# A last attention pipelined over batches: projections and power two ahead, head rows one ahead, output products one behind

**Profile.** The page is one execution under the profiler, slowest core; times in us unless marked ns, Lnnn a source line. Parts: engine busy times, 40 slices in busy tenths (PEclk is TensorE's granted clock), DMA queues, the critical chain, the costliest instruction groups (busy, mean ns, idle before and its releaser), DMA issues.

```text
span 1358.4 us, 57588 instructions
## 1 busy us (share of the span) xinstructions
PE 1026.0 (76%) x19697; PEld 784.2 (58%) x19697; DVE 1033.6 (76%) x5528; ACT 852.6 (63%) x4511; POOL 543.2 (40%) x1488
## 2 busy tenths in 40 slices
PE   2888888879777777777777777777776687777776
PEld 1444444434466666666666666666666466666665
DVE  1788888873499999999999999999994356666664
ACT  1688888771376766666666666666663155555554
POOL 2456666642144444444444434343432133333331
PEclk9999999998855555555555555555555567777776
DMA  8000000000000000000000000000000000000000
GB/s 304 9 1 2 2 2 2 2 2 0 1 2 0 0 0 0 0 0 0 0 0 0 0 0 0 0 0 0 0 0 1 0 8 7 6 8 8 8 8 12
DMA packets 10850, 13.42 MB, mean 10 GB/s; under 512 B 6036, under 2 KB 8728, under 8 KB 10648
## 3 DMA queue, kind: packets, MB, share of 16 engines
q1 hardware_dynamic: 10792, 12.67, 2.7%
HBM read 10.57 MB, written 2.10 MB: 9 GB/s over the span
## 4 chain that ended last, share of the span: by engine, by line
DVE 42%; PE 23%; ACT 13%; issue 13%; POOL 7%; DMA 1%; DVEq 1%; SPq 1%; POOLq 0%; ACTq 0%
DVE bank L1179 7%; DVE stage_base L1179 6%; POOL qk_rstd L1083 6%; DVE linear L1179 5%; DVE cubic L1179 5%; PE bank L458 5%; PE bank L522 3%; ACT q_squared L800 3%; DVE tanh_lo L1208 3%; DVE negmax L1123 3%; ACT tanh_hi L798 2%; DVE h_tile L1179 2%; ACT probs_t L729 2%; PE bank L437 2%; PE bank L637 2%
## 5 line engine op out<-in xcount | busy, mean ns | idle before, releaser
L539 PE MATMUL bank<-tanh_hi,coupling_parts 128*128 128x16 f16 x6144 | 247.2, 175 | 146.4 <-ACT tanh_hi L798 146.4
L539 PEld LDWEIGHTS bank<-tanh_hi,coupling_parts 128*128 128x128 bf16 x6144 | 203.3, 105 | 172.8 <-ACT tanh_hi L798 172.7
L553 PE MATMUL bank<-h_split,w_hh_parts 128*128 128x16 f16 x4608 | 205.6, 175 | 37.1 <-POOL h_split L1014 37.0
L1123 DVE TENSOR_REDUCE negmax<-bank 128x2 f32<-128x512 f32 x256 | 170.4, 688 | 59.7 <-PE bank L437 58.7
L553 PEld LDWEIGHTS bank<-h_split,w_hh_parts 128*128 128x128 bf16 x4608 | 176.0, 104 | 49.4 <-POOL h_split L1014 45.8
L798 ACT ACTIVATE tanh_hi<-bank 128x32 f16<-128x32 f32 x512 | 97.9, 191 | 147.5 <-DVE bank L1179 147.5
L729 ACT ACTIVATE probs_t<-bank 128x512 f32<-128x512 f32 x256 | 148.9, 601 | 16.0 <-PE bank L442 15.0
L555 PE MATMUL bank<-h_split,w_hh 128*128 128x16 f16 x1536 | 154.1, 174 | 0.0
L545 PE MATMUL bank<-tanh_lo,coupling 128*128 128x16 f16 x2048 | 135.3, 177 | 0.0
L1179 DVE SCALAR_TENSOR_TENSOR bank<-bank,stage_base 128x32 f32<-128x32 f32 x512 | 102.1, 199 | 35.6 <-PE bank L545 11.0
L1083 POOL TENSOR_TENSOR qk_rstd<-qk_mean,minus_half 128x32 f32<-128x32 f32 x16 | 86.8, 5426 | 96.1 <-DVE qk_mean L1337 96.1
(11 more groups left out here) (167 smaller groups left out, 2786.8 us busy)
## 6 DMA issues: line engine op xcount, KB each, us to landing
mask_rows<-in_cond_rows_dram SPq DMA_DIRECT2D x4, 512.0 KB, 7.5
SEQ<-in_x_seq_dram SPq DMA_DIRECT2D x1, 2048.0 KB, 14.8
out_dram<-out_sb SPq DMA_DIRECT2D x16, 128.0 KB, 1.7
GI<-in_x_cbn_dram SPq DMA_DIRECT2D x3, 512.0 KB, 7.6
w_hh_sb<-in_w_hh_dram SPq DMA_DIRECT2D x1, 768.0 KB
w_ih_sb<-in_w_ih_dram SPq DMA_DIRECT2D x1, 768.0 KB
w_qkv_sb<-in_w_qkv_dram SPq DMA_DIRECT2D x1, 768.0 KB
GI<-in_x_cbn_dram SPq DMA_DIRECT2D x2, 256.0 KB, 4.1
```

The lines of the kernel that those rows point to most:

```text
L539: mm(bank[s % 2][:, m * B:(m + 1) * B], coupling_parts[:, part, k, m * 128:(m + 1) * 128], tanh_hi[:, s % 2, k * B:(k + 1) * B], start=(pa ...
L553: mm(dst, w_hh_parts[:, part, k, columns], h_split[:, k, 0], start=(first and k == 0 and part == 0), stop=False, skip_group_check=True)
L1123: nc.vector.tensor_reduce(negmax0[:, u % 2, :, j], bank[i % 3][:].rearrange("p (c k) -> p c k", c=KC), AXIS_X, ALU.max, negate=True).then_ ...
```

**Timings so far.**

| what | before |
|---|---|
| median of 3 runs | 1376.27 us (1366.52 to 1377.29) |
| profiled execution: its own time | 1360.22 us |
| profiled execution: span | 1358.4 us |
| granted TensorE clock, mean of the span | 0.684 |
| busy PE / PEld | 1026.0 us (76%) / 784.2 us (58%) |
| busy DVE / ACT / POOL | 1033.6 (76%) / 852.6 (63%) / 543.2 us (40%) |

**Task.**

```python
# x: (16, 128, 256), emb: (16, 1, 256), 16 heads of width d = 16
def _rms_norm(x, g):
    return x * rsqrt(mean(x * x, axis=-1) + EPS) * g

def _L3_cond_ref(x, emb, W_emb, b_emb, g_norm, W_qkv, g_q, g_k, W_out):
    scale, shift = split(emb @ W_emb + b_emb, 2)
    xn = _rms_norm(x, g_norm) * (1.0 + scale) + shift
    q, k, v = heads(xn @ W_qkv)            # each (b, h, n, d)
    q = _rms_norm(q, g_q)                  # over the 16 columns of a head
    k = _rms_norm(k, g_k)
    attn = softmax(q @ k.T * d ** (-0.5))  # per batch and head
    o = merge_heads(attn @ v)
    return o + o @ W_out

x = x + _L0(x, cond); x = x + _L1(cond, x); x = x + _L2(cond, cond, x)
x = x + _L3_cond_ref(x, cond[:, None, :], ...)
```

**Modification.** The projection of q and k is parted from that of v and goes, with squares, means, gain and power, to batch b + 2 within body b; v's projection too, and its copy to batch b + 1 in the next body, into one of two buffers. Head rows of b + 1 stand between the second and third probability transposes, in banks 5 and 3. Output rows and final product of batch b - 1 stand in body b, all in bank 7. The output buffer lies on an older buffer, and two bodies form one turn of the loop. The diff is cut to its core; left out are the new bank numbers and the buffer index in the copies.

```diff
+HEAD_ROW_BANK = (5, 3)
...
-        v3_parts = sb("v3_parts", [128, 2, HEADS, V3], FP16)
+        v3_parts = sb("v3_parts", [128, 2, 2, HEADS, V3], FP16)
...
-        out_sb = sb("out_sb", [128, N])
+        out_sb = v_batch[:, 0].rearrange("p c h d -> p (c h d)")[:, 0:N]
...
-            body(0)
-            with nc.Fori(0, B - 2, engines=(engine_type,)) as u:
-                body(u + 1)
-            body(B - 1)
-
-        def has_next(b):
-            return not (isinstance(b, int) and b == B - 1)
+            body(0, 0)
+            with nc.Fori(0, (B - 4) // 2, engines=(engine_type,)) as u:
+                body(u * 2 + 1, 1)
+                body(u * 2 + 2, 0)
+            for b in range(B - 3, B):
+                body(b, b % 2)
+
+        def is_batch(b):
+            return not isinstance(b, int) or 0 <= b < B
...
-                def l3_project(b):
+                def l3_project_qk(b):
                     pe.wait_ge(xn_ready, b + 1)
+                    at_least(pe, qk_g_ready, b)
+                    for k in range(KC):
+                        i = mm(bank[1][:], xn[:, k], w_qkv_sb[:, k, 0:2 * N], start=(k == 0), stop=(k == KC - 1), skip_group_check=True)
+                    i.then_inc(qkv3_ready, 1)
+
+                def l3_project_v(b):
                     at_least(pe, v3_copied, b)
                     for k in range(KC):
-                        mm(bank[1][:], xn[:, k], w_qkv_sb[:, k, 0:2 * N], start=(k == 0), stop=(k == KC - 1), skip_group_check=True)
-                    for k in range(KC):
                         i = mm(bank[0][:, 0:N], xn[:, k], w_qkv_sb[:, k, 2 * N:], start=(k == 0), stop=(k == KC - 1), skip_group_check=True)
-                    i.then_inc(qkv3_ready, 1)
+                    i.then_inc(v3_projected, 1)
 
                 def l3_head_rows(b):
                     pe.wait_ge(qk3_ready, b + 1)
-                    at_least(pe, q3_copied, b)
-                    at_least(pe, k3_copied, b)
                     for w in range(2):
+                        at_least(pe, probs3_ready, (b - 1) * GROUPS + 2 + w)
                         for g in range(GROUPS):
-                            i = nc.tensor.transpose(bank[2 + w][:, g * T:(g + 1) * T], qk_pad[:, w, 4 * g:4 * g + 4].rearrange("p h d -> p (h d)"), identity[:])
+                            i = nc.tensor.transpose(bank[HEAD_ROW_BANK[w]][:, g * T:(g + 1) * T], qk_pad[:, w, 4 * g:4 * g + 4].rearrange("p h d -> p (h d)"), identity[:])
                         i.then_inc(head_rows_transposed, 1)
 
...
-                    if g == 0:
-                        at_least(pe, out_ready, b)
...
-                def l3_values(b, g):
+                def l3_values(b, p, g):
                     pe.wait_ge(probs3_t_lo_ready, b * GROUPS + g + 1)
                     if g == 0:
                         pe.wait_ge(v3_copied, b + 1)
-                        at_least(pe, o_ready, b)
+                        at_least(pe, out_ready, b)
                     for j in range(4):
                         h = 4 * j + g
                         for part in range(2):
                             for w in range(2):
-                                i = mm(bank[7][:, h * V3:(h + 1) * V3], probs3_t[:, g % 2, part, j], v3_parts[:, w, h], start=(h == 0 and part == 0 and w == 0), stop=(part == 1 and w == 1), skip_group_check=True)
+                                i = mm(bank[7][:, h * V3:(h + 1) * V3], probs3_t[:, g % 2, part, j], v3_parts[:, p, w, h], start=(h == 0 and part == 0 and w == 0), stop=(part == 1 and w == 1), skip_group_check=True)
                     i.then_inc(outputs3_ready, 1)
 
-                def l3_pe_body(b):
+                def l3_output_rows(b):
+                    pe.wait_ge(o_ready, b + 1)
+                    for k in range(KC):
+                        i = nc.tensor.transpose(bank[7][:, k * 128:(k + 1) * 128], o_sb[:, k * 128:(k + 1) * 128], identity[:])
+                    i.then_inc(o_transposed, 1)
+
+                def l3_final(b):
+                    pe.wait_ge(x3_taken, b + 1)
+                    pe.wait_ge(o_t_ready, b + 1)
+                    for k in range(KC):
+                        mm(bank[7][:, k * 128:(k + 1) * 128], x3_b[:, k], identity[:], start=(k == 0), stop=False, skip_group_check=True)
+                    for k in range(KC):
+                        i = mm(bank[7][:, 0:N], o_t[:, k], w_out_sb[:, k], start=False, stop=(k == KC - 1), skip_group_check=True)
+                    i.then_inc(final_ready, 1)
+
+                def l3_pe_body(b, p):
                     pe.wait_ge(q3_copied, b + 1)
                     pe.wait_ge(k3_copied, b + 1)
                     l3_scores(b, 0)
                     l3_scores(b, 1)
                     l3_scores(b, 2)
-                    if has_next(b):
-                        l3_project(b + 1)
+                    if is_batch(b - 1):
+                        l3_output_rows(b - 1)
+                    if is_batch(b + 2):
+                        l3_project_qk(b + 2)
                     l3_scores(b, 3)
                     l3_transposes(b, 0)
+                    if is_batch(b - 1):
+                        l3_final(b - 1)
                     l3_transposes(b, 1)
+                    if is_batch(b + 2):
+                        l3_project_v(b + 2)
+                    if is_batch(b + 1):
+                        l3_head_rows(b + 1)
                     l3_transposes(b, 2)
-                    l3_values(b, 0)
+                    l3_values(b, p, 0)
                     l3_transposes(b, 3)
-                    l3_values(b, 1)
-                    l3_values(b, 2)
-                    l3_values(b, 3)
-                    if has_next(b):
-                        l3_head_rows(b + 1)
-
-                    if has_next(b):
-                        pe.wait_ge(v3_copied, b + 2)
-                    pe.wait_ge(o_ready, b + 1)
-                    for k in range(KC):
-                        i = nc.tensor.transpose(bank[0][:, k * 128:(k + 1) * 128], o_sb[:, k * 128:(k + 1) * 128], identity[:])
-                    i.then_inc(o_transposed, 1)
-                    pe.wait_ge(x3_taken, b + 1)
-                    for k in range(KC):
-                        mm(bank[6][:, k * 128:(k + 1) * 128], x3_b[:, k], identity[:], start=(k == 0), stop=False, skip_group_check=True)
-                    pe.wait_ge(o_t_ready, b + 1)
-                    for k in range(KC):
-                        i = mm(bank[6][:, 0:N], o_t[:, k], w_out_sb[:, k], start=False, stop=(k == KC - 1), skip_group_check=True)
-                    i.then_inc(final_ready, 1)
-
-                l3_project(0)
+                    l3_values(b, p, 1)
+                    l3_values(b, p, 2)
+                    l3_values(b, p, 3)
+
+                for b in range(2):
+                    l3_project_qk(b)
+                    l3_project_v(b)
                 l3_head_rows(0)
                 l3_batches(mybir.EngineType.PE, l3_pe_body)
+                l3_output_rows(B - 1)
+                l3_final(B - 1)
...
-                    at_least(act, qkv3_ready, b)
+                    at_least(act, v3_projected, b)
...
-                def l3_copy_v(b):
-                    act.wait_ge(qkv3_ready, b + 1)
-                    act.wait_ge(qk_g_ready, b + 1)
-                    at_least(act, outputs3_ready, b * GROUPS)
-                    nc.scalar.activation(v3_parts[:, 0, :, 0:D3], bank[0][:, 0:N].rearrange("p (h d) -> p h d", d=D3), ACT.Copy).then_inc(v3_hi_ready, 1)
+                def l3_copy_v(b, p):
+                    act.wait_ge(v3_projected, b + 1)
+                    at_least(act, outputs3_ready, (b - 1) * GROUPS)
+                    nc.scalar.activation(v3_parts[:, p, 0, :, 0:D3], bank[0][:, 0:N].rearrange("p (h d) -> p h d", d=D3), ACT.Copy).then_inc(v3_hi_ready, 1)
 
...
+                def l3_output_copy(b):
+                    act.wait_ge(o_transposed, b + 1)
+                    nc.scalar.activation(o_t[:].rearrange("p k t -> p (k t)"), bank[7][:, 0:N], ACT.Copy).then_inc(o_t_ready, 1)
+
+                def l3_act_body(b, p):
+                    if is_batch(b + 1):
+                        l3_copy_v(b + 1, 1 - p)
                     l3_exponentials(b, 0)
                     l3_exponentials(b, 1)
-                    if has_next(b):
-                        l3_squares(b + 1)
+                    if is_batch(b - 1):
+                        l3_output_copy(b - 1)
                     l3_exponentials(b, 2)
+                    if is_batch(b + 2):
+                        l3_squares(b + 2)
                     l3_prob_highs(b, 0)
                     l3_exponentials(b, 3)
                     l3_prob_highs(b, 1)
+                    if is_batch(b + 1):
+                        l3_row_highs(b + 1)
                     l3_prob_highs(b, 2)
                     l3_prob_highs(b, 3)
-                    if has_next(b):
-                        l3_copy_v(b + 1)
-                        l3_row_highs(b + 1)
```

(117 more changed lines are left out.)

**Outcome.** New time over old: 0.969, so faster.

The changed kernel took 1328.41 us (median of 4 runs, 1319.99 to 1336.2) against 1371.39 us before (4 runs, 1362.63 to 1377.29): a ratio of 0.969, 95% interval 0.960 to 0.979, so 43 us less.

A forecast was written before the change was run, and what follows sets the result against it. With the ring through the power cut, TensorE was to bound a batch: 13.3 us plus waits of 0.5, 0.7 and 0.5 made 15.0. Saving 2.05 us on 15 batches, 31 us, less 2 gave 29: 1347 us, between 1329 and 1364.

The forecast's parts named there:

- the chain through the power sets the batch of 17.05 us: Last attention: a ring of waits from one POOL power to the next, 17.05 us, sets a batch; no engine is full.
- TensorE becomes the bound, 13.3 us a batch at a granted clock of 0.79: Last attention, once the ring is cut: TensorE's busy time, 13.3 us a batch at clock 0.79, becomes the limit.
- 1.7 us of waits stay: TensorE's remaining waits per batch: about 0.5 us at its start, 0.7 at its end, 0.5 for smaller hand-overs.
- small hand-overs: Smaller waits of TensorE within a batch, which may cost 0.5 us.
- start and end give 2 us back: Longer start and output products left over at the end cost about 2 us, cutting the saving from 31 to 29 us.
- 1347 us, between 1329 and 1364: Whole kernel: forecast time and range, with chance 0.84 for faster by over 1%.
- The rival, 18 us a batch because TensorE waits in order,: In-order TensorE waits hold back fourth scores and later transposes: 18 us a batch, about 1391 us; slower by over 1%: 0.04.

**Why the prediction was right in direction and short in size.**

The main cause of the gain is the order of the work around TensorE, all of it together. From before to after TensorE's idle time fell from 3.6 to 1.6 us a batch, and its products, the same in number, were busy 12.6 us instead of 13.5; that makes 17.07 to 14.27 us a batch. The mean granted clock rose little, from 0.80 to 0.83, and is not what the gain hangs on: with TensorE's waits filled by useless products, so that the granted clock was 0.97 before and 1.00 after, the batch fell from 15.82 to 12.62 us, 3.2 us, more than the 2.8 us of the change as it stands. But the clock decides whether a part of the change shows at all.

**Forecast: the chain through the power sets the batch of 17.05 us.** Half right. In the kernel before, with the power of 5.43 us replaced by a product of 0.25 us, the batch stayed at 17.06 us. The scale of the head rows also stood behind the fourth subtraction on VectorE, which ended 0.06 us after the power. Of two roads that end together the chain of waits had named one.

**Forecast: TensorE becomes the bound, 13.3 us a batch at a granted clock of 0.79.** This is the step that failed: busy time at a mixed clock was taken for an amount of work. The kernel before ran its head rows and output products behind waits, at 0.53 over 1182.2 to 1187.0 us. In their new places a product of the head rows took 273 ns for 424 and one of the final product 380 ns for 581, but one of q and k's projection, on which the low clock now falls, 945 ns for 618. After, TensorE was busy 12.6 us a batch, and with five extra products a batch in its waits and the clock at 1.00 the whole batch, those products included, took 12.62 us, less than the supposed bound. The page "Trainium Kernel Development and Optimization" of the Trainium skill says in "Performance Expectations" that matmul busy time is a bad metric for the distance to the roofline, because matmuls are pipelined. The runs agree that it misleads, here by the clock: 13.5, 12.6 and 15.3 us of it a batch were measured for the same products in three orders.

**Forecast: 1.7 us of waits stay.** Right in sum, with some luck in the parts: 1.6 us, of them 0.6 us ahead of the output rows (0.5 forecast), 0.6 and 0.3 us ahead of the last two values (0.7 forecast), and 0.1 us elsewhere, where 0.5 had been put for small hand-overs. With 12.6 for 13.3 us that gives 14.27 for 15.0 us, or 11 us over 15 batches.

**Forecast: start and end give 2 us back.** This second term failed too, by its sign. The stage, from the layer's first power to the end, lost 48.5 us (308.9 to 260.4); 15 times 2.80 us is 42.0, so 6.5 us came on top. The body of the first batch took 12.9 us for 21.0, 5.3 us more of a gain than a mean batch; the start ahead of it took 2.2 us less; the last body but one, which has no projection left to make, took 12.7 us; and from the last body's first scores to the end it took 2.5 us more.

**Forecast: 1347 us, between 1329 and 1364.** Measured 1328.4 us, 0.6 us below the range, in runs that spread from 1320 to 1336 us. That is 43 us below before, where 29 had been forecast, and before itself came out 5 us lower than the 1376.3 us from which 1347 was reckoned. The two terms above, 11 us and 8.5 us, less the 8 us by which the profiled run's stage started later, make the 11 us by which the profiled spans lie further apart (40 us) than forecast; the medians are 3 us further apart still.

**The rival, 18 us a batch because TensorE waits in order,** did not come with the whole change, but with a part of it: with the output products alone moved one batch behind, a batch took 19.0 us and the kernel 2% longer than before. With the output products alone taken back out of the change it took 1365.0 us, no faster than before, at a clock of 0.71, although TensorE was idle only 1.8 us a batch; with six extra products in its waits the same kernel took 1319.6 us.

Open stays why the changed kernel has a mean clock of 0.83, and 0.71 with its output products put back, and the kernel before 0.72 with its output products moved alone. That the waits let the clock fall is shown by filling them; which wait does it wasn't tried. The kernel with only the output products moved was not run with its waits filled, and that two bodies now form one turn of the loop was not run alone.

**What to carry to other kernels.**

Don't take TensorE's busy time at a mixed granted clock for a bound: re-price each group of products at the clock it will have in its new place, from rows at either level. Where a part of a reordering gains nothing or loses, look at the granted clock of each stretch before dropping it; idle and busy time per batch, side by side, tell a bad order from a good order at half clock. And before a chain of waits is cut, look at what else ends at the same instant, since a tie gives the whole chain to one of two causes.

**What the runs showed of the hardware that was not expected.**

Extra products that nothing reads made kernels faster: five a batch brought the changed kernel from 1328.4 to 1296.7 us (each beside runs of the kernel before, ratios 0.969 and 0.944), ten a batch the kernel before from 1366.9 to 1341.6 us.

Three kernels whose batches hold different chains, the kernel before, the same with a power 5.2 us shorter, and the changed one with its output products in their own batch, take 17.07, 17.06 and 17.07 us a batch, while their products are busy 13.5, 13.6 and 15.3 us. In the kernels whose clock stayed at 0.97 or more no two agree so. In the first and the last of them, looked at in stretches, the granted clock fell and rose within the batch; that this ties the length of their batches was not shown.
